# Second layer of the unique expert tiles in f16 halves instead of fp32

## What was changed

The second-layer weights of the four unique experts are no longer loaded as fp32 during the attention. They are loaded when the attention is done, into buffers that are free by then, and split into two f16 halves in the place of the fp32 weights: ScalarE makes the high half, VectorE the low half (three experts before the first tile, the fourth at tile 18). In each unique tile ScalarE copies `act`, scaled, into an f16 high half, VectorE computes the low half, and TensorE computes three f16 products for each of six blocks in the place of one fp32 product. VectorE takes the scale out when it adds the bias. Common tiles are unchanged.

```diff
+GS = 2.0 ** 6
...
+        e_2h = e_2[:, :, :].bitcast(F16)
+        w2_f = [probs[:, :, :, :].rearrange("p r c k -> p (r c k)")[:, 0:W2],
+                probs_t[:, :, :, :].rearrange("p r c k -> p (r c k)")[:, 0:W2], h_all[:, 0:W2], h_all[:, W2:2 * W2]]
+        act_hi, act_lo = q_sb[:, :, :].bitcast(F16), k_sb[:, :, :].bitcast(F16)
...
@@ sync
-                if within(i - 1, 4 * E) and i % 2 == 1:
+                if within(i - 1, 2 * E) and i % 2 == 1:
                     load_second((i - 1) // 2)
...
+                if i == NT + 3:
+                    for r in range(RG):
+                        sp.wait_ge(s_PT[r], NT)
+                    sp.wait_ge(s_O, NT)
+                    for x in range(E):
+                        a = (E + x) * WE + 2 * F
+                        sp.dma_start(w2_f[x], wexp[:, a:a + W2]).then_inc(s_second[x], 16)
...
@@ scalar
             act_e.wait_ge(s_warm, 2)
+            for x in range(E):
+                act_e.wait_ge(s_second[x], 16)
+                act_e.activation(e_2h[:, E + x, 0:W2], w2_f[x], ACT.Copy, scale=XS).then_inc(s_2hi, 1)
...
                     ins.then_inc(s_g[half], 1)
+                if t >= TC:
+                    act_e.wait_ge(s_g[1], t + 1)
+                    act_e.activation(act_hi[:, par, :], act[:, par, :], ACT.Copy, scale=GS).then_inc(s_ghi, 1)
...
@@ vector
-                dve.tensor_tensor(yb[:, :], bank[:, 5, 0:D], wide(b2_sb[:, ds(found[o], 1), :]), ALU.add).then_inc(s_yb, 1)
+                if o < TC:
+                    dve.tensor_tensor(yb[:, :], bank[:, 5, 0:D], wide(b2_sb[:, ds(found[o], 1), :]), ALU.add).then_inc(s_yb, 1)
+                else:
+                    stt(out=yb[:, :], in0=bank[:, 5, 0:D], scalar=1.0 / (XS * GS), in1=wide(b2_sb[:, ds(found[o], 1), :]),
+                        op0=ALU.mult, op1=ALU.add).then_inc(s_yb, 1)
...
+            def second_lo(x):
+                dve.wait_ge(s_2hi, x + 1)
+                stt(out=e_2h[:, E + x, W2:], in0=w2_f[x], scalar=XS, in1=e_2h[:, E + x, 0:W2],
+                    op0=ALU.mult, op1=ALU.subtract).then_inc(s_2lo, 1)
+            def act_low(o):
+                dve.wait_ge(s_ghi, o - TC + 1)
+                upto(dve, s_Y, o - 1)
+                stt(out=act_lo[:, o % 2, :], in0=act[:, o % 2, :], scalar=GS, in1=act_hi[:, o % 2, :],
+                    op0=ALU.mult, op1=ALU.subtract).then_inc(s_glo, 1)
+            for x in range(E - 1):
+                second_lo(x)
             dve.wait_ge(s_b2, 16)
             found = {}
             dve.wait_ge(s_route, 1)
...
                     rows_out(t - 2)
+                if TC <= t - 1 < TT:
+                    act_low(t - 1)
                 if t + 1 < TT:
                     rows_lo(t + 1)
                     copy_w1(t + 1)
                 if t in at_tile:
                     piece_lo(at_tile[t])
+                if t == TC - 1:
+                    second_lo(E - 1)
...
@@ tensor
-            pe.wait_ge(s_exp2, 16 * 2 * E)
+            pe.wait_ge(s_exp2, 16 * E)
...
-                    for c in range(FC):
+                    if o == TC:
+                        pe.wait_ge(s_2lo, E)
+                    if o >= TC:
+                        pe.wait_ge(s_glo, o - TC + 1)
+                        for c in range(FC):
+                            ah, al = act_hi[:, o % 2, c * P:(c + 1) * P], act_lo[:, o % 2, c * P:(c + 1) * P]
+                            wh, wl = (wide(e_2h[:, ds(found[o], 1), n * W2 + c * D:n * W2 + (c + 1) * D])
+                                      for n in range(2))
+                            pe.matmul(to, ah, wh, start=(c == 0), stop=False)
+                            pe.matmul(to, ah, wl, start=False, stop=False)
+                            ins = pe.matmul(to, al, wh, start=False, stop=(c == FC - 1))
+                    for c in range(FC if o < TC else 0):
                         ins = pe.matmul(to, act[:, 1 - par, c * P:(c + 1) * P],
                                         wide(e_2[:, ds(found[o], 1), c * D:(c + 1) * D]),
                                         start=(c == 0), stop=(c == FC - 1))
```

More of the change, by code:

```diff
@@ L195, in build @@
         scv = sb("scv", [P, NT], F32)
+        e_2h = e_2[:, :, :].bitcast(F16)
+        h_all = h[:, :, :].rearrange("p t d -> p (t d)")
+        w2_f = [probs[:, :, :, :].rearrange("p r c k -> p (r c k)")[:, 0:W2],
+                probs_t[:, :, :, :].rearrange("p r c k -> p (r c k)")[:, 0:W2], h_all[:, 0:W2], h_all[:, W2:2 * W2]]
+        act_hi, act_lo = q_sb[:, :, :].bitcast(F16), k_sb[:, :, :].bitcast(F16)
         st = stage
@@ L221, in build @@
         s_exp2 = sem("s_exp2")
+        s_second = [sem(f"s_second{n}") for n in range(E)]
+        s_2hi, s_2lo, s_ghi, s_glo = sem("s_2hi"), sem("s_2lo"), sem("s_ghi"), sem("s_glo")
         s_word = [sem(f"s_word{n}") for n in range(4)]
```

## The program it belongs to

```python
h = embed_and_layernorm(x)
h = h + attention(layernorm(h))
z = layernorm(h)
pc = softmax(z @ Wsc + bsc); route_c = argmax(pc)      # 4 common experts, capacity N / 4
pu = softmax(z @ Wsu + bsu); route_u = argmax(pu)      # 4 unique experts
# each expert: gelu(z @ W1 + b1) @ W2 + b2, W1 192 x 768, W2 768 x 192
out = h + common(z, route_c) + dropped * unique(z, route_u)
```

## Baseline

| | before |
|---|---|
| time, median of 3 runs | 337.01 us (336.96 to 338.54) |
| profiled execution: time, span | 337.46 us, 335.4 us |
| granted TensorE clock, mean | 0.942 |
| TensorE matmul busy | 268.9 us (80%) |
| VectorE busy | 217.7 us (65%) |
| ScalarE busy | 191.1 us (57%) |
| GpSimd busy | 193.8 us (58%) |
| second layer, L1287, 34 tiles | 74.5 us |
| gelu, L599, 34 tiles | 57.1 us |
| row halves, L579 ScalarE and L989 VectorE, mean of one | 384 ns, 418 ns |
| first-layer weight copy, L984 VectorE, mean of one | 755 ns |
| output rows, L998 and L1002 VectorE, mean of one | 358 ns, 321 ns |

### One profiled run, no edit

One profiled execution on the slowest core, in us unless ns is written; L12 is line 12 of the kernel. 1 busy time (PEld: TensorE's weight loads), 2 busy tenths in 40 slices (PEclk: granted clock), 3 DMA queues, 4 the chain that ended last, 5 costly groups with the idle time before them and its releaser, 6 DMA issues.

```text
span 335.4 us, 9950 instructions
## 1 busy us (share of the span) xinstructions
PE 268.9 (80%) x3518; PEld 247.9 (74%) x3518; DVE 217.7 (65%) x633; ACT 191.1 (57%) x584; POOL 193.8 (58%) x208
## 2 busy tenths in 40 slices
PE   0066888999999999975118999988998999999950
PEld 0055677888888888754007999978997999999940
DVE  1657999898988977662755877796664444444310
ACT  1217887989898988960205444553774555455510
POOL 5788548677878545245025455574665666664350
PEclk9999999999999999996557999997999999999995
DMA  3761004422613031314603133335452224341000
GB/s 95 235 263 38 15 26 132 115 73 81 205 43 112 29 109 44 106 32 116 235 16 96 29 58 51 59 40 139 98 109 45 49 44 59 53 56 18 2 1 0
DMA packets 18432, 26.21 MB, mean 78 GB/s; under 512 B 6704, under 2 KB 14608, under 8 KB 18384
## 3 DMA queue, kind: packets, MB, share of 16 engines
q1 hardware_dynamic: 11088, 17.29, 16.3%
q0 software_dynamic: 7296, 8.28, 13.6%
HBM read 19.65 MB, written 7.01 MB: 79 GB/s over the span
## 4 chain that ended last, share of the span: by engine, by line
PE 55%; DVE 12%; POOL 10%; ACT 8%; issue 7%; DMA 4%; DVEq 0%; POOLq 0%; ACTq 0%
PE bank L1048 20%; PE bank L1287 19%; ACT probs L512 5%; POOL xn L383 3%; DMA h<-in_word,ids_sb 3%; PE bank L1071 3%; PE bank L1042 3%; PE bank L1089 3%; POOL rstd L375 2%; PE bank L1043 2%; DVE negmax L789 2%; POOL xn L392 2%; POOL h L358 2%; DVE t_lo L730 1%; DVE stage L927 1%
## 5 line engine op out<-in xcount | busy, mean ns | idle before, releaser
L461 POOL DMA_INDIRECT out<-y,idx_out x34 | 55.7, 1638 | 52.8 <-DVE y L1002 50.8
L1287 PE MATMUL bank<-e,stage 128*128 x408 | 74.5, 333 | 0.8 <-DVE yb L998 0.8
L599 ACT ACTIVATE stage<-bank,b_sb 128x128 f32<-128x128 f32 x204 | 57.1, 368 | 25.9 <-PE bank L1048 25.5
L1287 PEld LDWEIGHTS bank<-e,stage 128*128 128x128 f32 x408 | 66.3, 192 | 1.0 <-issue 1.0
L1048 PE MATMUL bank<-xg_hi,w 128*128 128x128 f16 x612 | 62.7, 223 | 0.0
L1048 PE MATMUL bank<-xg_lo,w 128*128 128x128 f16 x408 | 60.7, 223 | 0.0
L512 ACT ACTIVATE probs<-bank,negmax 128x128 f32<-128x128 f32 x192 | 53.7, 408 | 5.0 <-DVE negmax L789 4.9
L1048 PEld LDWEIGHTS bank<-xg_hi,w 128*128 128x128 f16 x612 | 53.3, 100 | 0.4
L449 POOL DMA_INDIRECT xg<-xrows,idx_in x34 | 35.9, 1056 | 26.5 <-DVE idx_in L940 16.5
L998 DVE TENSOR_TENSOR yb<-bank,b_sb 128x192 f32<-128x192 f32 x34 | 12.2, 358 | 54.1 <-PE bank L1287 49.4
L579 ACT ACTIVATE xg_hi<-bank 128x256 f16<-128x256 f32 x34 | 13.1, 384 | 56.8 <-PE bank L1043 56.8
(11 more groups left out here) (201 smaller groups left out, 654.4 us busy)
## 6 DMA issues: line engine op xcount, KB each, us to landing
w_f<-in_wexp SPq DMA_DIRECT2D x8, 768.0 KB, 4.5
e<-in_wexp SPq DMA_DIRECT2D x8, 576.0 KB, 4.5
out<-h SPq DMA_DIRECT2D x16, 96.0 KB, 1.7
xrows<-xn SPq DMA_DIRECT2D x16, 96.0 KB, 1.7
stage<-in_wqkvp SPq DMA_DIRECT2D x2, 576.0 KB, 4.2
b_sb<-in_b SPq DMA_DIRECT2D x1, 768.0 KB, 4.5
xg<-xrows,idx_in POOLq DMA_INDIRECT x34, 3.2
out<-y,idx_out POOLq DMA_INDIRECT x34, 3.6
```

The source lines that it names most:

```text
L461: pool.indirect_dma_start(out=out, out_offset=bass.IndirectOffsetOnAxis(ap=idx_out[:, o:o + 1], axis=0), in_=y[:, o % YB, :], in_offset=No ...
L599: ins = act_e.activation(act[:, par, f * P:(f + 1) * P], bank[:, 2 * par + half, (f % 3) * P:(f % 3 + 1) * P], ACT.Gelu, bias=b1_sb[:, ds( ...
L1287: ins = pe.matmul(to, act[:, 1 - par, c * P:(c + 1) * P], wide(e_2[:, ds(found[o], 1), c * D:(c + 1) * D]), start=(c == 0), stop=(c == FC ...
```

## Timing with the edit

Change in run time: +0.27%.

| | before | after |
|---|---|---|
| time, median of 15 runs | 337.55 us | 338.69 us |
| ratio after to before | | 1.0027, 95% interval 1.0015 to 1.0039 |
| profiled execution: time, span | 337.46, 335.4 us | 337.89, 336.2 us |
| TensorE matmul busy | 268.9 us (80%) | 264.4 us (79%) |
| VectorE busy | 217.7 us (65%) | 235.7 us (70%) |

The kernel became about 1 us slower, where some 4 us faster had been forecast. TensorE's recorded busy time is 4.5 us lower, and the time shows none of it.

A forecast was written before the change was run, and what follows sets the result against it. TensorE was taken to set the pace in the unique stage, with VectorE's latency barely fitting. 337.0 us less 6.7 for the tiles, plus 0.5 for the last tile and 2.0 for the start, gave about 332.8 us, range 330.2 to 336.2.

The forecast's parts named there:

- 6.7 us saved in the unique tiles: Unique stage: 0.45 us saved a tile, from 3.90 to 3.45 us, over fifteen tiles 6.7 us.
- 2.0 us lost at the start: Expert stage start: three weight splits ahead of the expert lookup on VectorE make the stage start some 2.0 us later.
- 0.5 us at the end: Last tile: it pays the new latency openly, for which 0.5 us is taken off the saving.
- 3.45 us: Unique stage: expected time of a tile after the change, 0.45 us less than before.
- the 3.37 us that the prediction had for TensorE alone: Unique tile: with eighteen f16 matmuls for six fp32 ones, TensorE alone could go 0.53 us faster, at 3.37 us.
- the low half waits on VectorE behind the previous tile's output rows: Unique tile, VectorE: the latency barely fits, with output rows placed 3.4 to 3.5 us after the one before.
- forecast 0.91: Between gelu and second layer: the added 768-wide ScalarE copy takes about 0.91 us.
- forecast 0.96: Between gelu and second layer: the added 768-wide VectorE subtraction takes about 0.96 us.
- ScalarE and VectorE have time for them: Unique tile: busy work becomes about 3.0 us on ScalarE and 2.9 us on VectorE; both fit.
- the second layer takes about 1.5 us: Unique tile, TensorE: eighteen f16 matmuls of 192 columns take about 1.48 us, in place of 2.01 us.
- The way to "not faster": Unique tiles: gelu, copy, subtraction, output rows hold a tile at 3.9 us, about 339.5 us; within 0.5% 0.10, slower 0.07.
- about 1.9 us would be hidden: Expert stage start: VectorE moves back 4.1 us but had about 1.9 us of slack against the first gather.

## Review

### Why the prediction was wrong

The forecast was 332.8 us, from 6.7 us saved in the unique tiles, 2.0 us lost at the start and 0.5 us at the end. Measured were 338.69 us against 337.55 us before.

**The main cause.** The saving in the unique tiles did not come: a tile went from 3.90 to 3.82 us, not to 3.45 us. VectorE worked through its instructions in the order of the program, and there the new subtraction, which makes the low half of `act`, stands behind the bias add and the scaling of the previous tile's output. In the trace its input was ready at 289.96 us, and it started at 290.81 us. The bias add waits for TensorE's previous second layer, and the next second layer waits for the subtraction. That is a loop of 3.77 us, almost as long as the old tile. When only the order on VectorE was changed, so that the subtraction came before the scaling, a tile took 3.41 us, close to the 3.37 us that the prediction had for TensorE alone, the trace showed no wait of TensorE, and the kernel took 331.55 us, 0.9841 of the time before.

**The step that failed.** The prediction saw this wait ("the low half waits on VectorE behind the previous tile's output rows, which I place 3.4 to 3.5 us after the one before") and mis-sized it by about 0.35 us: the trace has 3.77 us for the loop and 3.82 us for a tile. The prediction gives no terms for its figure. The recorded times on the loop (1.47 us from the first to the last matmul, 0.36 bias add, 0.33 scaling, 0.94 subtraction) add up to 3.10 us, so its figure leaves 0.3 to 0.4 us for what passes between the instructions, and the trace has 0.67 us. The largest pieces are 0.40 us from the start of the last second-layer matmul to the bias add that reads its result, and 0.25 us from the end of the subtraction to TensorE's next matmul. The prediction had placed the loop only about 0.1 us above TensorE's expected 3.37 us, so every tenth left out went straight into each tile.

The Trainium skill, page "Perfetto Trace Analysis", section "Summary: the profiler window per engine type", lists semaphore propagation as hidden from the recorded window of VectorE, ScalarE and TensorE, and TensorE's end as an estimate. The trace agrees: the 0.25 us from subtraction to matmul are in no instruction's duration.

**What was right.** The copy (0.84 us, forecast 0.91) and the subtraction (0.95 us, forecast 0.96) have about the forecast sizes, ScalarE and VectorE have time for them, and with the subtraction in the better place the second layer takes about 1.5 us, as forecast, and the kernel 331.55 us: the saving was there to be had. The way to "not faster" that the prediction named, a chain that holds a tile near 3.9 us and gives 339.5 us, is what happened; all outcomes but "faster" had been given 0.17 together.

**The start.** The prediction had 2.0 us of delay from the three early weight splits: 4.1 us more on VectorE, of which about 1.9 us would be hidden (the difference is nearer 2.2). The trace shows 1.6 us at the first tile, but that the size came near is luck, for it came another way. VectorE's first weight copy started only 1.63 us later (176.46 against 174.83 us), without the 2.10 us of idle that stood before it in the kernel before, and VectorE then still idled 0.66 us. What was late were GpSimd's first two gathers, which took 2.00 and 2.10 us beside the splits instead of 1.10 and 1.33 us. With the splits moved into the first tiles the gathers were back at 1.10 and 1.33 us, and yet the timed runs gained only about 0.5 us (ratio 1.0013 instead of 1.0027), which is not clear of the noise. Between the two traces, too, most of the delay is gone later: it grew to 2.5 us while TensorE's clock was at its lower level for longer (granted clock 0.50 up to 184 us, before up to 180 us), but at 228 to 232 us the clock fell to 0.50 in the profile of the kernel before and not in that of the changed kernel, and after that the changed kernel was only 0.9 us behind (234.37 against 233.50 us). No run shows a cost of 2.0 us in the total, and what the start costs in the timed runs stays open.

**The end.** The last tiles' open latency cost 0.9 us (11.36 us from the first layer of tile 32 to the last bias add, 10.48 us before), where the prediction had allowed 0.5 us. In the traces this took back the 0.9 us that twelve unique tiles had saved together (46.78 against 45.89 us).

### What to carry to other kernels

When work is moved from the busiest engine to a chain of others, write down the loop that goes once around all engines, with what passes between the instructions, and compare it with the busiest engine's own time. Here a margin of about 0.1 us was planned, and the time between instructions, 0.67 us a loop, was more than the plan left room for. Where an engine with spare time idles before an instruction that waits, look at what stands behind that instruction in its program order. Moving one short instruction there was worth 6 us, more than the whole change had been forecast to bring.

### What the runs showed of the hardware

A gather issued by GpSimd took 2.00 us, and the next one 2.10 us, when each began 0.1 to 0.3 us after VectorE had started a subtraction with two inputs from SBUF, one f32 and one f16; without these subtractions they took 1.10 and 1.33 us. Running side by side is not enough: with the subtractions in halves and moved, one gather that began 0.10 us after the start of a half took 1.53 us, and three that began within 0.02 us of one took 0.99 us.

TensorE's granted clock was 0.84 on average from 225 to 236 us in three of the six profiles, the kernel before among them, and stayed at 1.00 in the other three. In the kernel before, TensorE worked 0.63 us of the 3 us from 225 to 228 us, while VectorE finished the routing of the unique experts; then it was busy without a break; in that stretch the clock fell to 0.50, its lower level (1.2 of 2.4 GHz), and it was back at 1.00 from 232 us. The changed kernel had a like pause (0.11 us of work from 228 to 230 us) and no fall. In the slowed tile of the run with the splits moved, the two layers took 2.38 and 2.96 us instead of 1.67 and 2.01 us, a loss of 1.66 us that is there in one profile and not in another of a nearly identical kernel.
